# A two-layer attention and expert kernel: first-layer keys as differences of tiles four apart, and a new prologue and first phase

## The chip, the cores and the metric

One core of one Trainium2 chip. The engines are TensorE (PE; PEld is its weight load), VectorE (DVE), ScalarE (ACT), GpSimd (POOL) and SyncE (SP), which issues most DMAs. Each has its own instruction stream and waits on semaphores. The metric is the device time of one execution in microseconds (us), the median of the runs shown.

## The reference, cut to what matters

```python
x = x + tanh(g_xattn[0]) * L0_xattn(layernorm(x), ctx_1024, Wq, bq, Wk, bk, Wv, bv)
x = x + tanh(g_ffn[0])   * L0_ffn(layernorm(x), ...)      # gated cell, one step
x = x + tanh(g_xattn[1]) * L1_xattn(layernorm(x), ctx_1024, mask, ln_t, ln_a, Wq, ..., ln_p)
x = x + tanh(g_ffn[1])   * L1_ffn(layernorm(x), ...)      # 32 experts, top 6, anchors, shared
# L0_xattn: q = x1 @ Wq.T + bq; k = ctx @ Wk.T + bk; v = ctx @ Wv.T + bv
#           softmax(q @ k.T / sqrt(128)) @ v
# L1_xattn: k and v from a = layernorm(ctx) * g + b, scores of masked keys at -1e9
```

There are 1024 queries and 6404 keys of width 128. The result is wanted at close to fp32 accuracy.

## The kernel before

The queries are two halves (`h`) of 512. The keys are 51 tiles of 128 (`NT`), the last with 4 rows, in 13 groups of four (`GRP`, `NG` = 12). After a prologue, `main(ph)` runs over the 51 tiles four times: phases 0 and 1 are layer 0 for the halves 0 and 1, phases 2 and 3 are layer 1. Then `moe()` does the experts. Each engine's order is written by hand: all of them walk the same `i`, and semaphores join them.

Numbers are split into a high fp16 part and a low remainder, so a product is three fp16 matmuls. Tile `t` of layer 0 takes four on PE in `scores` (L1197 to L1200): one with `augw` and `aug` that writes a per-query shift into the PSUM bank `sco[:, c % 4]`, so that no exponent overflows, then key high times query high, high times low, and low times high. PE works three tiles ahead with this. ACT takes the exponential twice (`exps`, L529 fp16 and L530 fp32). DVE (`low_p`, L737) or, for 18 tiles of each of the phases 1 and 2, POOL (L343) subtracts the two for the low part. PE then multiplies with the values in `pv`, 12 matmuls of 128 or 129 columns (L1220 to L1222).

The shift of a half comes from the largest score of each query. For half 0 this is done in the prologue: `first_max` (PE L1105, DVE L677) for all 13 groups. For the next half it is done during the phase before: `max_mm` (PE L1171) into the bank `bk6` and `max_g` (DVE L741), 52 times in a phase; `mx_plan` says at which tile. `shift` turns the maxima into the rows of `aug` by an fp32 matmul with `ones` (L1242), an ACT cast and a DVE subtraction.

The prologue loads the context (`ctx_nat`) in four chunks, splits it (ACT `high` L391, DVE `low` L653), transposes both halves on PE (`turn`, L1061), copies them to `c_key` on ACT (L398), and computes query half 0 and half 1 (`query0`: L1085 with Wq, L1088 with Wk, L1092 for the bias term). It also computes each key's mean by matmuls (`sums`, L1072) and its spread by 51 ACT squares (`spread`, L406), which POOL's `column` turns into scale and offset for layer 1 with a power (L323). In phase 0, one group of four every three tiles, the layer-1 form of the context is made: DVE `prep_rows` (L748), ACT `prep_split` (L536), DVE `prep_low` (L755), PE `turn_h` (L1234) and ACT `prep_out` (L542).

## Time and profile before

| | us |
|---|---|
| three runs | 548.51, 549.39, 548.53 |
| their median | 548.53 |
| the profiled execution | 547.39 |
| its span in the trace | 545.6 |

All times in the trace count from the span's start. The busy time of an engine is the union of its instructions. Matmuls are pipelined: a 128x512 fp16 matmul shows 0.38 us from start to end, but the next one can start after about 0.22. What an instruction costs its engine in a row of equal ones is therefore read from the distance of the starts.

### The profile page before, as it was taken

How to read it: one execution, taken by the hardware profiler on the slowest of the kernel's cores; microseconds unless marked ns; L12 is line 12 of the kernel's file. 1: busy time of each engine (PE TensorE's matmuls, PEld its weight loads, DVE VectorE, ACT ScalarE, POOL GpSimd, SP SyncE). 2: the span in 40 equal slices, each digit the busy share in tenths (PEclk: the TensorE clock that was granted, in tenths of full speed). 3: DMA queues.
4: the chain of work that ended last, by engine and by line, in shares of the span. 5: the costliest groups of instructions: out<-in, count | busy, mean ns of one | idle time of the engine just before them, and what ended most of it. 6: DMA issues, size and time to landing. Idle time of an engine off the chain costs nothing.

```text
span 545.6 us, 11599 instructions
## 1 busy us (share of the span) xinstructions
PE 498.5 (91%) x4669; PEld 324.4 (59%) x4669; DVE 413.5 (76%) x861; ACT 376.3 (69%) x717; POOL 119.0 (22%) x126
## 2 busy tenths in 40 slices
PE   4876899999999999999999999998989997769996
PEld 2642366666667666666667655666667764336664
DVE  4799699899886454887589599868865567997774
ACT  5779877677666675445899955687979965345553
POOL 1005400000001013551000155202000034346554
PEclk9999899999999999999999999999999998999999
DMA  8500000000450000000300000000029600029800
GB/s 304 85 9 0 1 1 2 1 2 1 96 105 2 2 1 1 1 2 1 95 7 2 1 1 1 2 1 2 1 69 215 133 1 0 1 55 205 178 1 19
DMA packets 20677, 21.95 MB, mean 40 GB/s; under 512 B 7980, under 2 KB 13584, under 8 KB 20624
## 3 DMA queue, kind: packets, MB, share of 16 engines
q1 hardware_dynamic: 19904, 20.82, 16.9%
q8 instruction: 36, 0.59, 0.5%
q10 hardware_dynamic: 720, 0.39, 0.3%
q14 instruction: 17, 0.14, 0.1%
HBM read 20.43 MB, written 0.79 MB: 39 GB/s over the span
## 4 chain that ended last, share of the span: by engine, by line
PE 66%; DVE 20%; ACT 9%; issue 2%; POOL 2%; DMA 1%; POOLq 0%; ACTq 0%; DVEq 0%
PE acc L1220 7%; PE acc L1221 6%; PE acc L1222 6%; PE sco L1198 6%; PE sco L1200 6%; PE sco L1199 6%; PE bk L1171 6%; DVE mx L741 4%; ACT h_val L406 4%; PE sco L1197 3%; DVE p_lo L737 3%; DVE mx L677 2%; PE sco L1366 2%; PE sco L1367 2%; PE sco L1365 2%
## 5 line engine op out<-in xcount | busy, mean ns | idle before, releaser
L737 DVE TENSOR_TENSOR p_lo<-p_f,p_hi 128x512 f16<-128x512 f32 x168 | 113.6, 686 | 47.7 <-ACT p_f L530 46.9
L741 DVE TENSOR_REDUCE mx<-bk 128x1 f32<-128x512 f32 (+1 forms) x156 | 98.4, 665 | 20.7 <-PE bk L1171 20.4
L529 ACT ACTIVATE p_hi<-sco 128x512 f16<-128x512 f32 (+1 forms) x102 | 61.4, 602 | 46.5 <-PE sco L1200 45.1
L529 ACT ACTIVATE p_hi<-sco,ck 128x512 f16<-128x512 f32 (+1 forms) x102 | 70.8, 694 | 28.2 <-PE sco L1200 25.4
L1220 PE MATMUL acc<-h_val,p_hi 128*128 128x129 f16 (+1 forms) x408 | 74.5, 219 | 6.9 <-DVE p_lo L737 5.4
L1220 PE MATMUL acc<-c_val,p_hi 128*128 128x129 f16 (+1 forms) x408 | 74.5, 219 | 1.0 <-DVE scr L777 0.6
L1221 PE MATMUL acc<-c_val,p_hi 128*128 128x128 f16 (+1 forms) x408 | 74.5, 220 | 0.0
L1221 PE MATMUL acc<-h_val,p_hi 128*128 128x128 f16 (+1 forms) x408 | 74.4, 220 | 0.0
L1222 PE MATMUL acc<-c_val,p_lo 128*128 128x129 f16 (+1 forms) x408 | 74.4, 219 | 0.0
L1222 PE MATMUL acc<-h_val,p_lo 128*128 128x129 f16 (+1 forms) x408 | 74.3, 219 | 0.0
L364 POOL TENSOR_TENSOR p_lo<-p_f,p_hi 128x512 f16<-128x512 f32 x42 | 48.9, 1164 | 105.1 <-ACT p_hi L583 105.1
L530 ACT ACTIVATE p_f<-sco,ck 128x512 f32<-128x512 f32 (+1 forms) x102 | 70.4, 690 | 0.0
L530 ACT ACTIVATE p_f<-sco 128x512 f32<-128x512 f32 (+1 forms) x102 | 61.1, 599 | 0.0
L343 POOL TENSOR_TENSOR p_lo<-p_f,p_hi 128x512 f16<-128x512 f32 x36 | 41.7, 1160 | 63.4 <-ACT p_f L530 63.4
L1220 PEld LDWEIGHTS acc<-h_val,p_hi 128*128 128x128 f16 (+1 forms) x408 | 39.5, 97 | 21.8 <-DVE p_lo L737 10.6
L1220 PEld LDWEIGHTS acc<-c_val,p_hi 128*128 128x128 f16 (+1 forms) x408 | 39.5, 97 | 12.8 <-DVE p_lo L737 2.1
L1221 PEld LDWEIGHTS acc<-c_val,p_hi 128*128 128x128 f16 (+1 forms) x408 | 39.6, 97 | 11.0
L1221 PEld LDWEIGHTS acc<-h_val,p_hi 128*128 128x128 f16 (+1 forms) x408 | 39.6, 97 | 9.8
L312 POOL TENSOR_TENSOR lnrs<-lnve,mhalf 128x4 f32<-128x4 f32 x10 | 12.9, 1287 | 140.1 <-DVE lnve L634 101.4
L583 ACT CAST p_hi<-p_f 128x512 f16<-128x512 f32 x42 | 25.8, 613 | 22.7 <-DVE p_f L1014 22.7
L1222 PEld LDWEIGHTS acc<-c_val,p_lo 128*128 128x128 f16 (+1 forms) x408 | 40.0, 98 | 0.0
L1222 PEld LDWEIGHTS acc<-h_val,p_lo 128*128 128x128 f16 (+1 forms) x408 | 40.0, 98 | 0.0
(270 smaller groups left out, 1204.4 us busy)
## 6 DMA issues: line engine op xcount, KB each, us to landing
ctx_nat<-in_ctx_dram SPq DMA_DIRECT2D x3, 768.0 KB, 7.1
ctx_nat<-cw_rows SPq DMA_DIRECT2D x2, 1024.0 KB, 14.2
h_val<-cw_rows SPq DMA_DIRECT2D x2, 1024.0 KB, 13.8
ctx_nat<-cw_rows SPq DMA_DIRECT2D x2, 512.0 KB, 6.0
c_val<-cw_rows SPq DMA_DIRECT2D x2, 512.0 KB, 18.8
h_val<-cw_rows SPq DMA_DIRECT2D x2, 512.0 KB, 6.4
h_key<-cw_rows SPq DMA_DIRECT2D x2, 512.0 KB, 19.3
ctx_nat<-in_ctx_dram SPq DMA_DIRECT2D x1, 896.0 KB, 10.7
```

The source lines that it names most:

```text
L343: nc.gpsimd.tensor_tensor(p_lo[:, c % GRP, :], p_f[:, c % GRP, :], p_hi[:, c % GRP, :], ALU.subtract).then_inc(sem("p_low_pool"), 1)
L364: nc.gpsimd.tensor_tensor(p_lo[:, s, :], p_f[:, s, :], p_hi[:, s, :], ALU.subtract).then_inc(sem("hid_lo"), 1)
L529: nc.scalar.activation(p_hi[0:n, s, :], sco[0:n, s, :], ACT.Exp, scale=ATT_SCALE / PROD, bias=away)
L530: nc.scalar.activation(p_f[0:n, s, :], sco[0:n, s, :], ACT.Exp, scale=ATT_SCALE / PROD, bias=away).then_inc(sem("exps"), 1)
L737: V.tensor_tensor(p_lo[0:n, s, :], p_f[0:n, s, :], p_hi[0:n, s, :], ALU.subtract).then_inc(sem("p_low"), 1)
L741: V.reduce_max(mx[:, j, g:g + 1], bank[:, 0:n], axis=AX.X).then_inc(sem("mx"), 1)
L1171: T.matmul(bank[:, 0:n], qs[:, (ph + 1) % 2, j * D:(j + 1) * D], keys[:, 0, g * GRP:min(NT, g * GRP + GRP), :].rearrange("p t d -> p (t d) ...
L1198: T.matmul(sco[:, s, :], kk[:, 0, t, :], q_hi[:, h, :], start=bool(L), stop=False)
L1199: T.matmul(sco[:, s, :], kk[:, 0, t, :], q_lo[:, h, :], start=False, stop=False)
L1220: T.matmul(out, hi, val[:, C_F:C_F + PVW], start=t == 0 and q % 2 == 0, stop=False, skip_group_check=True)
L1221: T.matmul(out[:, 0:D], hi, val[:, C_L:C_L + D], start=False, stop=False, skip_group_check=True)
L1222: last = T.matmul(out, lo, val[:, C_F:C_F + PVW], start=False, stop=t == FULL, skip_group_check=True)
```

## The change

In words, by what each engine does:

- **Keys.** `c_key` holds, for the tiles from 4 on, tile `t` minus tile `t - 4`. PE forms it while it transposes: `turn` multiplies tile `t` by an identity and tile `t - 4` by a negative one (`nid16`) into one PSUM bank. The low half is transposed as four matmuls to fp32, copied by ACT to `k_f`, and POOL subtracts the high half (`k_lo`). There are 28 such units (`TURNS`): 26 of keys and two of weights.
- **Scores.** The bank `sco[:, c % 4]` isn't started anew for each tile in layer 0: tile `t` adds its three products to what tile `t - 4` left there. The shift is added once in each of the four banks. In phase 0 that is one fp32 matmul each with `ones` and `scr` (`first_shift`, L1248), in phase 1 one with `augw` in the first four tiles (L1266). The other 47 tiles of each of the two phases have three score matmuls. The maxima of layer 0 are summed on in PSUM the same way, so `mx_plan` goes through all groups for one quarter of the queries, then the next.
- **Query.** Wq and Wk are multiplied together once (`m0`), so each half needs one 512-column fp32 matmul in place of two. Half 1 moves from the prologue into the tiles 0 to 5 of phase 0.
- **Prologue.** `sums` and `spread` go. DVE takes each key's mean and variance with BN_STATS (`stats`), 8 tiles in the prologue and 43 in phase 0. POOL computes the low half of the values (`v_f`, then `low_v`, for the groups 2 to 12) and of the keys (`k_lo`, 12 groups). ident moves from SP's DMA queue to third place on ACT's; Wk, bq and bk move to the front of SP's, ahead of the context.
- **Phase 0.** POOL takes the low part of 36 tiles (`P0_LOW`) and all 13 `prep_low`; `column` is spread over the phase. `prep_rows` is shared: ACT has the odd groups, DVE the even ones, with another form of instruction. The first maximum matmul of a tile stands ahead of the tile's scores. Every pass of `turn_h` is three groups later.

The core of the diff:

```diff
+        P0_LOW = [t for t in range(4, 49) if t not in (9, 10, 11, 18, 19, 20, 30, 31, 32)]
+        ACT_ROWS = [g for g in range(NG + 1) if g % 2]
+        COL_AT = (8, 17, 29)
...
         def mx_plan(ph, i):
-            if ph == 0 and i < 44:
-                more = range(18, 42, 3)
-                todo = [(i // 4, i % 4)]
...
+            if ph == 0 and 6 <= i < 46:
+                n = [2 if m > 9 and m % 3 == 0 else 1 for m in range(6, 46)]
+                k = sum(n[:i - 6])
+                return k, [((k + m) % (NG + 1), (k + m) // (NG + 1)) for m in range(n[i - 6])]
...
@@ gpsimd
+            for g in range(2, NG + 1):
+                t0, n = span(g)
+                pool.wait_ge(sem(f"in_c{sum(t0 >= hi for _, hi in CHUNKS)}"), 16)
...
+                nc.gpsimd.tensor_scalar(v_f[:, t0:t0 + n, :], ctx_nat[:, t0:t0 + n, :], SPLIT, None, ALU.mult).then_inc(sem("v_f"), 1)
+                if g > 2:
+                    low_v(g - 1)
+            low_v(NG)
+            for g in range(1, NG + 1):
+                t0, n = span(g)
+                pool.wait_ge(sem("ct_out"), UNITS.index(("lo", g)) + 1)
+                nc.gpsimd.tensor_tensor(c_key[:, 1, t0:t0 + n, :], k_f[:, t0:t0 + n, :], c_key[:, 0, t0:t0 + n, :],
+                                        ALU.subtract).then_inc(sem("k_lo"), 1)
...
+            column(0)
+            for t in range(4, 51):
+                if t in P0_LOW:
+                    low_p(t)
+                if t in COL_AT:
+                    column(COL_AT.index(t) + 1)
+                if t % 3 == 2 and 0 <= t // 3 - 3 <= NG:
+                    prep_low(t // 3 - 3)
...
@@ vector
+            def prep_rows(tiles):
...
+                    last = V.scalar_tensor_tensor(ctx_nat[:, t, :], ctx_nat[:, t, :], ck[:, 3, t:t + 1],
+                                                  ck[:, 4, t:t + 1].broadcast_to([128, D]), ALU.mult, ALU.add)
...
@@ tensor
+                for j in range(n):
+                    t, o = t0 + j, out[:, j * D:(j + 1) * D]
...
+                    last = T.matmul(o, c_val[:, t, C_F:C_F + D], ident16[:, :], start=j == 0, stop=False, skip_group_check=True)
+                    last = T.matmul(o, c_val[:, t - GRP, C_F:C_F + D], nid16[:, :], start=False, stop=kind == "hi", skip_group_check=True)
+                    if kind == "lo":
+                        T.matmul(o, c_val[:, t, C_L:C_L + D], ident16[:, :], start=False, stop=False, skip_group_check=True)
+                        last = T.matmul(o, c_val[:, t - GRP, C_L:C_L + D], nid16[:, :], start=False, stop=True, skip_group_check=True)
...
+            def first_shift(t):
+                T.matmul(sco[:, t, :], ones[:, :], scr[:, :, :].rearrange("p t d -> p (t d)"), start=False, stop=True,
+                         skip_group_check=True).then_inc(sem("scores"), 1)
...
-                if L == 0:
-                    T.matmul(sco[:, s, :], augw[:, :], aug[:, ph, :], start=True, stop=False)
-                T.matmul(sco[:, s, :], kk[:, 0, t, :], q_hi[:, h, :], start=bool(L), stop=False)
...
+                if ph == 0 and t % GRP == 0:
+                    pe.wait_ge(sem("k_lo"), t // GRP)
+                if ph == 1 and t < GRP:
...
+                    T.matmul(sco[:, s, :], augw[:, :], aug[:, :], start=True, stop=False, skip_group_check=True)
+                T.matmul(sco[:, s, :], kk[:, 0, t, :], q_hi[:, h, :], start=bool(L) or c < GRP, stop=False, skip_group_check=True)
...
+                if ph == 0 and t % GRP == 0:
+                    if t >= 2 * GRP:
+                        pe.wait_ge(sem("v_lo"), t // GRP - 1)
...
@@ the last maxima are in: PE's way into phase 0
             first_scores(1)
-            shift(0)
+            for u in units(NG + 1):
+                turn(u)
+            pe.wait_ge(sem("dg"), 1)
+            first_shift(0)
             first_scores(2)
+            first_shift(1)
+            first_shift(2)
```

**PE, one tile of phase 0.** Before, from tile 12's scores to the first three value matmuls of that tile's turn:

```order
L1197 MATMUL sco<-aug,augw 128x512
L1198 MATMUL sco<-q_hi,c_key 128x512
L1199 MATMUL sco<-q_lo,c_key 128x512
L1200 MATMUL sco<-q_hi,c_key 128x512
L1171 MATMUL bk<-c_key,q_hi 128x512
L1220 MATMUL acc<-c_val,p_hi 128x129
L1221 MATMUL acc<-c_val,p_hi 128x128
L1222 MATMUL acc<-c_val,p_lo 128x129
```

Now, from the first maximum matmul of a tile with two of them (L1232 is `max_mm`, L1267 to L1269 are the scores, L1298 to L1300 the values):

```order
L1232 MATMUL bk<-c_key,q_hi 128x512
L1267 MATMUL sco<-q_hi,c_key 128x512
L1268 MATMUL sco<-q_lo,c_key 128x512
L1269 MATMUL sco<-q_hi,c_key 128x512
L1298 MATMUL acc<-c_val,p_hi 128x129
L1299 MATMUL acc<-c_val,p_hi 128x128
L1300 MATMUL acc<-c_val,p_lo 128x129
```

The `augw` matmul is gone, and the maximum matmul of the tile comes ahead of the scores.

**POOL, from the prologue into phase 0.** Before (L312 is a layer norm's root, L321 to L331 one `column`):

```order
L312 TENSOR_TENSOR lnrs<-lnve,mhalf 128x4 x2
L321 TENSOR_SCALAR ck<-ck 128x12
L323 TENSOR_TENSOR ck<-ck,mhalf 128x12
L327 TENSOR_TENSOR ck<-ck 128x12
L329 TENSOR_TENSOR ck<-ck 128x12
L331 TENSOR_TENSOR ck<-ck 128x12
```

Now (L357 `low_v`, L372 `k_lo`, L375 a memset, L348 the root for query half 1, L382 to L392 `column(0)`, L403 `low_p`):

```order
L357 TENSOR_TENSOR c_val<-h_val,c_val 128x3x128
L372 TENSOR_TENSOR c_key<-h_key,c_key 128x512 x11
L372 TENSOR_TENSOR c_key<-h_key,c_key 128x384
L375 MEMSET h_val 128x51
L348 TENSOR_TENSOR lnrs<-lnve,mhalf 128x4
L382 TENSOR_SCALAR ck<-ck 128x8
L384 TENSOR_TENSOR ck<-ck,mhalf 128x8
L388 TENSOR_TENSOR ck<-ck 128x8
L390 TENSOR_TENSOR ck<-ck 128x8
L392 TENSOR_TENSOR ck<-ck 128x8
L403 TENSOR_TENSOR p_lo<-p_f,p_hi 128x512 x5
```

Ahead of these rows stand ten more passes of L357 and the eleven of `v_f`. The low parts of the tiles 4 to 8 come only behind all of it.

**DVE, phase 0.** Before, one group of tiles (L737 `low_p`, L741 a maximum, L748 `prep_rows`, L755 `prep_low`):

```order
L737 TENSOR_TENSOR p_lo<-p_f,p_hi 128x512
L741 TENSOR_REDUCE mx<-bk 128x1
L748 TENSOR_SCALAR ctx_nat<-ctx_nat,ck 128x128 x4
L737 TENSOR_TENSOR p_lo<-p_f,p_hi 128x512
L741 TENSOR_REDUCE mx<-bk 128x1
L737 TENSOR_TENSOR p_lo<-p_f,p_hi 128x512
L741 TENSOR_REDUCE mx<-bk 128x1
L755 TENSOR_TENSOR h_val<-ctx_nat,h_val 128x4x128
```

Now, at the tiles 17 and 18, with the start of 19 (L819 a maximum, L815 `low_p`, L732 and L735 `stats`, L826 `prep_rows`):

```order
L819 TENSOR_REDUCE mx<-bk 128x1
L815 TENSOR_TENSOR p_lo<-p_f,p_hi 128x512
L732 BN_STATS kst<-ctx_nat 128x6
L735 BN_AGGR ck<-kst 128x2
L826 SCALAR_TENSOR_TENSOR ctx_nat<-ctx_nat,ck 128x128 x2
L819 TENSOR_REDUCE mx<-bk 128x1
L815 TENSOR_TENSOR p_lo<-p_f,p_hi 128x512
L732 BN_STATS kst<-ctx_nat 128x6
L735 BN_AGGR ck<-kst 128x2
L826 SCALAR_TENSOR_TENSOR ctx_nat<-ctx_nat,ck 128x128
L819 TENSOR_REDUCE mx<-bk 128x1 x2
```

The maximum stands ahead of the low part, which most tiles no longer have here; the statistics are new.

## Rows read from the trace of the kernel before

**Rows 1.** Busy time by stage: prologue, phases 0, 1 and 2.
```profile
core 0: us, PE busy (x) PEld busy (x) DVE busy (x) ACT busy (x) POOL busy (x), PEclk, DMA share, GB/s
0.00:63.50 63.50, 43.47 (x318) 23.68 (x318) 47.29 (x84) 46.48 (x138) 16.20 (x35) 0.97 0.31 86
63.50:164.20 100.70, 98.61 (x971) 65.30 (x971) 90.64 (x191) 73.68 (x133) 1.11 (x5) 1.00 0.14 28
164.20:267.60 103.40, 102.58 (x931) 67.24 (x932) 67.40 (x136) 63.23 (x116) 23.72 (x21) 1.00 0.01 1
267.60:365.10 97.50, 94.11 (x883) 61.39 (x883) 77.17 (x157) 77.51 (x136) 23.55 (x20) 1.00 0.06 15
```
**Rows 2.** Timeline of PE, phase 0: start, length, line, tiles, count.
```profile
122.58 0.38 PE L1197 MATMUL sco<-aug,augw 128*128 128x512 bf16 x1
122.80 0.38 PE L1198 MATMUL sco<-q_hi,c_key 128*128 128x512 f16 x1
...
124.80 0.61 PE L1234 MATMUL bk<-ident,h_val 128*128 128x128 f16 x8
125.24 0.38 PE L1197 MATMUL sco<-aug,augw 128*128 128x512 bf16 x1
...
127.00 0.38 PE L1197 MATMUL sco<-aug,augw 128*128 128x512 bf16 x1
...
128.76 0.38 PE L1197 MATMUL sco<-aug,augw 128*128 128x512 bf16 x1
```
**Rows 3.** Timeline of PE: two tiles' starts in phase 1, two in phase 2.
```profile
227.53 0.38 PE L1197 MATMUL sco<-aug,augw 128*128 128x512 bf16 x1
...
229.78 0.38 PE L1197 MATMUL sco<-aug,augw 128*128 128x512 bf16 x1
...
331.29 0.38 PE L1198 MATMUL sco<-q_hi,h_key 128*128 128x512 f16 x1
...
333.36 0.38 PE L1198 MATMUL sco<-q_hi,h_key 128*128 128x512 f16 x1
```
**Rows 4.** Timeline of DVE, prologue: its first and last maxima.
```profile
17.74 2.36 DVE L677 TENSOR_REDUCE mx<-sco 128x2 f32<-128x1024 f32 x2 [1.57 <-PE sco L1105]
...
54.76 1.29 DVE L677 TENSOR_REDUCE mx<-sco 128x2 f32<-128x520 f32 x2
```
**Rows 5.** Groups of ACT, 36 to 60 us.
```profile
L406 ACT ACTIVATE h_val<-ctx_nat,ck 128x128 f16<-128x128 f32 x51 | 19.7, 394 | 0.0
```
**Rows 6.** Timeline of PE, prologue.
```profile
16.64 1.91 PE L1105 MATMUL sco<-c_key,q_hi 128*128 128x512 f16 x4
...
47.11 1.12 PE L1085 MATMUL bk<-opT,wT 128*128 128x512 f32 x2 [0.39 <-ACT opT L415]
...
57.86 1.86 PE L1242 MATMUL bk<-scr,ones 128*128 128x512 f32 x2
...
63.53 0.23 PE L1220 MATMUL acc<-c_val,p_hi 128*128 128x129 f16 x1 [0.40 <-DVE p_lo L737]
```
**Rows 7.** Busy time and granted clock, 55.9 to 59.3 us, columns as in rows 1.
```profile
55.90:59.30 3.40, 3.40 (x8) 1.11 (x7) 1.73 (x9) 3.40 (x19) 1.00 (x4) 0.51 0.00 0
```
**Rows 8.** POOL: one group of the page, one row of the timeline.
```profile
L343 POOL TENSOR_TENSOR p_lo<-p_f,p_hi 128x512 f16<-128x512 f32 x36 | 41.7, 1160 | 63.4 <-ACT p_f L530 63.4
...
60.37 2.74 POOL L323 TENSOR_TENSOR ck<-ck,mhalf 128x15 f32<-128x15 f32 x1
```
**Rows 9.** Timeline of DVE and POOL at 477 us.
```profile
477.29 0.29 DVE L981 TENSOR_TENSOR gt<-gt 128x128 f32<-128x128 f32 x1
...
477.46 1.15 POOL L364 TENSOR_TENSOR p_lo<-p_f,p_hi 128x512 f16<-128x512 f32 x1 [2.46 <-ACT p_hi L583]
477.62 1.14 DVE L983 TENSOR_TENSOR gt<-gt 128x128 f32<-128x128 f32 x1
```
**Rows 10.** DMA issues: count, KB, us from issue to landing.
```profile
p_f<-in_L_xattn_Wq_dram ACTq DMA_DIRECT2D x1, 64.0 KB, 4.8
...
cols<-in_L_xattn_bq_dram ACTq DMA_DIRECT2D x1, 0.5 KB, 7.4
```

547 lines of the change are left out of this document (285 added, 262 removed).

## The prediction

> **What bounds the kernel now.** I read the busy times by stage first [rows 1]. In phase 0 PE is busy 98.6 of 100.7 us and in phase 1 102.6 of 103.4, so both last as long as PE's own instructions take; DVE follows in phase 0 with 90.6, and nobody else is near. In the prologue no engine is full: PE 43.5, DVE 47.3, ACT 46.5 of 63.5 us. There it is a chain: DVE's first maxima start at 17.74 and the last starts at 54.76, 1.29 long, so they end at 56.05 [rows 4]; the first value matmul follows at 63.53 [rows 6]. ACT's 51 squares (19.7 us, and about as many accumulator reads) [rows 5] run beside these maxima.
>
> The single tile shows the price of what goes. A 512-column fp16 matmul holds PE 122.80 - 122.58 = 0.216 us. A phase-0 tile with one maximum takes 128.76 - 127.00 = 1.76 us, and one with two maxima and a `turn_h` takes 125.24 - 122.58 = 2.66 [rows 2]. The 12 value matmuls are thus 1.76 - 5 x 0.216 = 0.68. PE's own work in the larger tile is four scores and two maxima, 6 x 0.216 = 1.30, with 0.68 and with 0.44 for `turn_h` (124.80 to 125.24) 2.42, so 0.24 of it is waiting.
>
> The sum is made against the profiled execution, 547.39 us. The median is 548.53, 1.14 more, and I carry that over.
>
> **Phase 1: -9.5.** 47 of 51 tiles lose one matmul; the first four keep it. There is a template for what is left, since phase 2 already has three score matmuls and the same maxima. In the 18 tiles with three maxima, a tile takes 229.78 - 227.53 = 2.25 us in phase 1 and 333.36 - 331.29 = 2.07 in phase 2 [rows 3], 0.18 less rather than 0.216, as DVE's maxima come near. That is 18 x 0.18 = 3.2. The other 29 are bounded by PE alone: 29 x 0.216 = 6.3. Sum 9.5. PE can't gain more than 47 x 0.216 = 10.2. Where PE has less to do between two steps of `mid`, a wait may show: phase 2 has 97.5 - 94.1 = 3.4 us of idle PE against 0.8 in phase 1 [rows 1], but it also splits the expert weights, which phase 1 doesn't. So I take 8 to 10.2.
>
> **Phase 0: -6.5.** The same 47 tiles: -10.2. Query half 1 comes in: four fp32 transposes, one 512-column fp32 matmul (about 1.0, the first of the pair in [rows 6] at full clock is 1.12 with its drain) and eight small ones, together about 2.6. DVE gets lighter: 36 low parts and 13 `prep_low` leave it, against 43 statistics and half of `prep_rows`. A tile with two maxima still waits: both use one bank, and the second matmul now stands behind three scores (0.65) while matmul, drain and DVE's reduction need about 1.1, a wait of 0.3 to 0.4 where it was 0.24 to 0.4. There are 12 such tiles for 8 before: +1. ACT gets 24 `prep_rows` instructions, 24 x 0.39 = 9.4 us at the length of a square of the same size [rows 5], and some copies: 73.7 + 11 = 85 of the 94 us that remain [rows 1], no bound. Sum -10.2 + 2.6 + 1 = -6.6, taken as -6.5.
>
> POOL is new as a link of each tile. It works 1.16 us for a low part [rows 8]; per three tiles three of these and one `prep_low`, 4.6 us, against PE's 3 x 1.33 + 4 x 0.216 + 0.44 + 0.35 = 5.6. The three later `column` passes hold it 3 to 4 us each (the power of 15 columns alone 2.74 [rows 8]), and the tiles just behind each are left to DVE, so I let it cost nothing. It decides from 5.6 us per three tiles. Range of the phase: -8.5 to 0.
>
> **Prologue: -5.5.** Step by step, from the rows:
> - The start. Everything on PE, ACT's identity casts too, now waits for ident, third on ACT's queue. Before, the second there (64 KB, issued at 1.2) took 4.8 us to land and the third (0.5 KB, at 1.7) 7.4 [rows 10]. So ident lands between 6.5 and 9, later than before. Against that the query path has one fp32 matmul and one copy less. With ident at 7.4 I get: casts and first split to 8.9, copies to 9.8, the fp32 matmul at half speed (1.86 [rows 6]) to 11.9, the second key unit and its copy to 13.3, the query's copy to 14.0, the first two maximum matmuls to 15. DVE's first maximum starts 2.7 earlier.
> - The maxima themselves stay: 24 of about 1.13 (2.36 for two with their end [rows 4]) and two of 0.62, 28.4 us. Of the other 38.3 - 28.4 = 9.9 us between their start and end, two splits of the low half, the mask's arithmetic, a normalisation and a low query go; a layer norm's statistics and small things remain, which I put at 2.0. That would end at 15 + 28.4 + 2.0 = 45.5. But PE is slow at first: four 512-column matmuls took 1.91 us at 16.64 [rows 6], twice the 0.216 each, and in the first rows of `TURNS` PE has two or three units between two maxima (about 0.9 us for eight 128-column matmuls at that speed). I count 3.3 us of waiting for DVE there, and 1.4 in the rows with a high and a low unit (1.35 + 0.86 us on PE at full clock against DVE's 2.27). The maxima end at 50.2, 5.9 earlier.
> - From there to the first value matmul it was 63.53 - 56.05 = 7.5. The new path on PE is two score triples, 28 matmuls of 0.057, four fp32 matmuls of 0.95 and two more triples: 1.3 + 1.6 + 3.8 + 1.3 = 8.0 from the last group's first half at 49.5, so 57.5 to 58. I take 58.0, 5.5 earlier.
> - POOL's backlog. 11 `v_f`, 11 `low_v` and 12 `k_lo` at 1.16 are 39.4 us from about 10, so 49.5; the last `k_lo` waits for PE's last unit at 52.4 anyway and ends at 54.5. A root, a memset and `column(0)`, which waits for DVE at tile 2, put the low part of tile 4 at about 64.6. PE, with query half 1 in between, wants it at 64.5. It just fits. `v_f` has one input and no row of its own; I take the 1.16 of the two-input form. Less would free POOL and gain nothing, since `k_lo` waits for PE; for more, see rival 2.
>
> The range of the prologue is -1 to -8.
>
> **Two rules of the Trainium skill.** A DVE instruction with both inputs in SBUF took 1.14 us where its like took 0.29: it started inside a POOL subtraction and ended with it [rows 9]. The Trainium skill, "SBUF — State Buffer", section "Who interferes with whom", states that such a DVE instruction contends with a GpSimd one that reads SBUF, through a shared read interface; by that rule, the trace agrees. ident on ACT's queue: the second and third transfers there landed late while SP's large ones ran [rows 10]. The Trainium skill, "DMA: Bandwidth & Descriptors", section "Queues, rings and completion order", states that an engine of the DMA takes its rows in turn, packet by packet; that agrees with these landings and speaks against the new place of ident.
>
> **The rivals.**
> 1. *PE becomes the bound of the prologue.* Granted clock 0.51 between 55.9 and 59.3 [rows 7] is the 1.2 GHz level, and the fp32 pair there took 1.86 instead of 1.12 [rows 6]. PE had been waiting for DVE ahead of that. If the four new fp32 matmuls and the last units meet that level, the 8.0 us on PE grow by up to 8; with a late ident the prologue gives -1 to +3. Price 5 to 7: 532 to 535. Against it: PE has 28 units more and waits less.
> 2. *POOL becomes the bound at the start of phase 0 or behind a `column`.* If `v_f` takes 1.5 times my price, or tile 4's low part is 5 us late, and each column costs 2: 527 + 5 to 15, so 532 to 542.
> 3. *Slower than before.* POOL and DVE block each other in phase 0: DVE's `prep_rows` and its own low parts have both inputs in SBUF. If each of POOL's instructions waits for one of DVE's, 0.6 us more, it takes 4 x 1.76 = 7.0 per three tiles instead of 4.6. From 5.6 on PE waits; at 7.0 over 15 such triples the phase is 21 us longer, and the whole gain is gone: 548 to 552. Against it: most of DVE's time there is maxima from PSUM, and maxima beside POOL's low parts in phase 1 kept 2.25 a tile [rows 3].
> 4. *It doesn't do what it says.* If summing on in PSUM needed the shift or a fresh start again, or the third product held PE longer, only the prologue would be gained: 543. The trace has sums of three products in one bank at 0.216 each, so I give it little.
> 5. *Better.* The double maxima overlap fully and PE isn't late in the prologue: 547.39 + 1.14 - 8 - 8.5 - 10 = 522 and below.
>
> **How the numbers follow.** 547.39 - 5.5 - 6.5 - 9.5 = 525.9 for a profiled execution; with 1.14, 527.0. Chances: the forecast (522 to 532) 0.66, rival 1 0.12, rival 2 0.11, rival 3 0.04, rival 4 0.02, rival 5 0.05. The range 521 to 536 takes in the forecast, rival 1 and the lower half of rival 2, about 0.83. A measurement of this kernel tells about 0.2% (1.1 us) from no change; faster by more 0.95, within it 0.01, slower 0.04.
>
> **What would show it.** In the changed kernel's trace: the first value matmul at 57.5 to 58.5, DVE's last first-maximum ending at about 50; from there to the first value matmul 7.5 us at granted clock 1.00; phase 0 in 94 us with idle PE under 4 and single-maximum tiles of 1.55; phase 1 in 94 with the three-maxima tiles at 2.07; POOL's subtractions at 1.16 and PE waiting for them less than 2 us in all. Waits of `pv` for POOL's `p_lo` above 5 us, DVE instructions of 1.1 us where 0.3 is normal, or clock 0.5 beyond 22 us would prove me wrong, as would a change in the phases 2, 3 or the experts, which keep their instructions.

## The result, and the profile after

The changed kernel takes 543.27 us as the median of 20 runs (539.35 to 547.55), against 548.53 before in the runs shown above and 548.51 in the 20 runs beside it: the ratio is 0.9898, 95% interval 0.9878 to 0.9919. It is faster, by 1.0%, and the predicted 527.0 and its range of 521 to 536 are missed. The profiled execution took 539.35 us with a span of 537.6; it is the fastest of the 20. The runs lie in two groups: ten from 539.35 to 542.29 with a mean granted clock of 0.989 to 0.991, ten from 544.26 to 547.55 with 0.981 to 0.987, the slowest of which the ratio leaves out, as it lies over 1.5% above the fastest.

Busy time by stage of the changed kernel, columns as in [rows 1]: prologue, phases 0 to 3, the experts, and a stretch in them.

```profile
core 0: us, PE busy (x) PEld busy (x) DVE busy (x) ACT busy (x) POOL busy (x), PEclk, DMA share, GB/s
0.00:56.90 56.90, 44.73 (x400) 30.08 (x401) 41.26 (x82) 28.32 (x50) 45.92 (x52) 0.97 0.33 96
56.90:163.30 106.40, 93.86 (x948) 62.58 (x946) 82.11 (x215) 81.97 (x157) 69.91 (x70) 1.00 0.05 11
163.30:258.10 94.80, 93.18 (x883) 61.41 (x884) 67.09 (x136) 62.31 (x115) 23.74 (x21) 1.00 0.10 19
258.10:355.70 97.60, 94.16 (x884) 61.48 (x885) 77.20 (x157) 77.71 (x137) 23.58 (x20) 1.00 0.06 15
355.70:430.10 74.40, 70.23 (x777) 51.15 (x777) 50.52 (x133) 64.05 (x102) 2.76 (x2) 1.00 0.37 78
430.10:537.50 107.40, 90.84 (x791) 56.17 (x790) 80.38 (x163) 51.43 (x97) 51.64 (x44) 0.97 0.28 59
445.30:452.10 6.80, 5.75 (x25) 3.13 (x26) 3.68 (x7) 5.09 (x11) 3.02 (x3) 0.50 0.01 2
```

Beside [rows 1] the prologue is 6.6 us shorter and phase 1 8.6, phases 2 and 3 are the same, and **phase 0 is 5.7 us longer**, though PE's busy time in it fell from 98.6 to 93.9. The experts, whose instructions are unchanged, take 107.4 us for 106.0, with 6.8 us at the lower clock level (0.50) where the kernel before had 3.4. Sum: -6.6 + 5.7 - 8.6 + 1.4 = -8.1, and the profiled times differ by 539.35 - 547.39 = -8.0.

Who PE waits for in phase 0 of the changed kernel (total us, times, longest):

```profile
PE bk L1232 <- DVE mx L819: 5.2, 9, 1.8
PE bk L1312 <- POOL h_val L398: 2.9, 2, 1.6
PE acc L1298 <- POOL p_lo L403: 1.1, 2, 0.7
PE bk L1318 <- DVE scr L924: 1.0, 1, 1.0
```

L1232 is the maximum's matmul, which waits until DVE has read the bank; L1312 is `turn_h`, which waits for POOL's `prep_low`. Measured tile by tile against its own instructions (0.216 us a 512-column matmul, 0.68 for the values, 0.44 for `turn_h`), phase 0 has 90.1 us of work and 16.3 of waiting. The worst place, tiles 10 to 12, in the timelines of DVE, POOL and PE of the changed kernel:

```profile
79.52 0.25 DVE L735 BATCH_NORM_AGGREGATE ck<-kst 128x2 f32<-128x6 f32 x2
79.68 1.60 DVE L826 SCALAR_TENSOR_TENSOR ctx_nat<-ctx_nat,ck 128x128 f32<-128x128 f32 x2
81.20 0.68 DVE L819 TENSOR_REDUCE mx<-bk 128x1 f32<-128x512 f32 x1
...
82.47 0.32 DVE L826 SCALAR_TENSOR_TENSOR ctx_nat<-ctx_nat,ck 128x128 f32<-128x128 f32 x1
```
```profile
76.13 1.16 POOL L398 TENSOR_TENSOR h_val<-ctx_nat,h_val 128x512 f16<-128x512 f32 x1
77.24 3.89 POOL L403 TENSOR_TENSOR p_lo<-p_f,p_hi 128x512 f16<-128x512 f32 x3
81.09 1.20 POOL L398 TENSOR_TENSOR h_val<-ctx_nat,h_val 128x512 f16<-128x512 f32 x1
```
```profile
79.15 0.39 PE L1232 MATMUL bk<-c_key,q_hi 128*128 128x512 f16 x1 [0.40 <-DVE mx L819]
...
81.93 0.39 PE L1232 MATMUL bk<-c_key,q_hi 128*128 128x512 f16 x1 [1.75 <-DVE mx L819]
```

Two `prep_rows` instructions of DVE (L826), 0.32 us each where nothing is beside them (82.47), take 1.60 here: the second starts inside POOL's third low part, which ends at 81.13, and ends 0.15 after it. The maximum whose bank PE needs stands behind them on DVE, starts at 81.20 instead of about 80.3, and PE waits 1.75 us. Of the 27 rows 13 are longer than 0.4 us, and those 13 are 7.2 us longer than 0.34 each.

The other place is the column. POOL and then PE of the changed kernel:

```profile
90.65 2.92 POOL L384 TENSOR_TENSOR ck<-ck,mhalf 128x16 f32<-128x16 f32 x1
93.64 0.76 POOL L388 TENSOR_TENSOR ck<-ck 128x16 f32<-128x16 f32 x1
...
95.02 2.27 POOL L398 TENSOR_TENSOR h_val<-ctx_nat,h_val 128x512 f16<-128x512 f32 x2
```
```profile
96.23 0.62 PE L1312 MATMUL bk<-ident,h_val 128*128 128x128 f16 x8 [1.36 <-POOL h_val L398]
```

`prep_low` stands behind a `column` of 4.7 us, two of them run back to back at 95.02, and `turn_h` is late. So far this is one trace. The experiments ask which of the two it is, and how much each costs.

### The profile page after: what moved, and what is told of

Its sections match the earlier page's. It is cut to its first block, busy times and chain, and to the rows that moved or that the text cites. A ratio compares the mean times of both kernels' runs of the same rounds, so it can differ in the third digit from the quotient of the medians.

```text
span 537.6 us, 11717 instructions
## 1 busy us (share of the span) xinstructions
PE 487.0 (91%) x4680; PEld 322.9 (60%) x4680; DVE 398.6 (74%) x882; ACT 365.8 (68%) x653; POOL 217.5 (40%) x208
## 4 chain that ended last, share of the span: by engine, by line
PE 65%; DVE 21%; ACT 5%; POOL 4%; issue 3%; DMA 1%; SPq 0%; POOLq 0%; ACTq 0%; DVEq 0%
PE acc L1298 7%; PE acc L1299 6%; PE acc L1300 6%; PE bk L1232 6%; PE sco L1267 5%; PE sco L1269 5%; PE sco L1268 5%; DVE mx L770 4%; DVE mx L819 4%; DVE p_lo L815 2%; ACT p_hi L587 2%; PE sco L1444 2%; PE sco L1445 2%; PE sco L1446 2%; PE bk L1456 1%
## 5 line engine op out<-in xcount | busy, mean ns | idle before, releaser
L815 DVE TENSOR_TENSOR p_lo<-p_f,p_hi 128x512 f16<-128x512 f32 x132 | 89.2, 691 | 48.8 <-ACT p_f L588 48.4
L819 DVE TENSOR_REDUCE mx<-bk 128x1 f32<-128x512 f32 (+1 forms) x156 | 98.5, 666 | 26.6 <-PE bk L1232 26.2
L403 POOL TENSOR_TENSOR p_lo<-p_f,p_hi 128x512 f16<-128x512 f32 x72 | 83.8, 1169 | 79.1 <-ACT p_f L588 78.9
L436 POOL TENSOR_TENSOR p_lo<-p_f,p_hi 128x512 f16<-128x512 f32 x42 | 48.9, 1165 | 106.5 <-ACT p_hi L663 106.5
L1298 PE MATMUL acc<-h_val,p_hi 128*128 128x129 f16 (+1 forms) x408 | 74.5, 220 | 6.9 <-DVE p_lo L815 5.4
L1298 PE MATMUL acc<-c_val,p_hi 128*128 128x129 f16 (+1 forms) x408 | 74.5, 219 | 3.4 <-DVE p_lo L815 1.3
L1299 PE MATMUL acc<-c_val,p_hi 128*128 128x128 f16 (+1 forms) x408 | 74.5, 220 | 0.0
L1300 PE MATMUL acc<-c_val,p_lo 128*128 128x129 f16 (+1 forms) x408 | 74.4, 219 | 0.0
L1300 PE MATMUL acc<-h_val,p_lo 128*128 128x129 f16 (+1 forms) x408 | 74.3, 219 | 0.0
L1298 PEld LDWEIGHTS acc<-h_val,p_hi 128*128 128x128 f16 (+1 forms) x408 | 39.5, 97 | 21.8 <-DVE p_lo L815 10.6
L348 POOL TENSOR_TENSOR lnrs<-lnve,mhalf 128x4 f32<-128x4 f32 x10 | 12.9, 1289 | 97.0 <-DVE lnve L714 60.5
L1298 PEld LDWEIGHTS acc<-c_val,p_hi 128*128 128x128 f16 (+1 forms) x408 | 39.5, 97 | 15.5 <-DVE p_lo L815 3.3
L1299 PEld LDWEIGHTS acc<-c_val,p_hi 128*128 128x128 f16 (+1 forms) x408 | 39.6, 97 | 10.7 <-issue 0.3
L1300 PEld LDWEIGHTS acc<-c_val,p_lo 128*128 128x128 f16 (+1 forms) x408 | 40.0, 98 | 0.0
L1300 PEld LDWEIGHTS acc<-h_val,p_lo 128*128 128x128 f16 (+1 forms) x408 | 40.0, 98 | 0.0
```

Of the source, the lines that this page charges most:

```text
L403: nc.gpsimd.tensor_tensor(p_lo[:, c % GRP, :], p_f[:, c % GRP, :], p_hi[:, c % GRP, :], ALU.subtract).then_inc(sem("p_low_pool"), 1)
L436: nc.gpsimd.tensor_tensor(p_lo[:, s, :], p_f[:, s, :], p_hi[:, s, :], ALU.subtract).then_inc(sem("hid_lo"), 1)
L815: V.tensor_tensor(p_lo[0:n, s, :], p_f[0:n, s, :], p_hi[0:n, s, :], ALU.subtract).then_inc(sem("p_low"), 1)
L819: V.reduce_max(mx[:, j, g:g + 1], bank[:, 0:n], axis=AX.X).then_inc(sem("mx"), 1)
L1298: T.matmul(out, hi, val[:, C_F:C_F + PVW], start=t == 0 and q % 2 == 0, stop=False, skip_group_check=True)
L1299: T.matmul(out[:, 0:D], hi, val[:, C_L:C_L + D], start=False, stop=False, skip_group_check=True)
```

## The experiments

My theories after the trace: **A**, the columns stand in front of `prep_low`; **B**, DVE's instructions are held by POOL's; **C**, ScalarE (5.1 to 5.4 us of work in three tiles of 5.5) is the bound. Only phase 0 is compared, from its first value matmul to that of phase 1, since phases 1 to 3 took the same in all the runs (94.8, 97.5, 74.5). In some profiled runs PE's clock was at its lower level for 3.4 us within phase 0. Such a stretch lengthens the tiles it meets: by 1.66 us at both places in e16, which is the changed kernel unaltered, and by 1.66 in e1, e3, e7 and e14. "Net" takes off 1.66 for each (1.48 in e8, as measured there). Each row is one profile; outside its two stretches e16 took the same as the first profile of this kernel in every tile, within 0.06 us, so differences of some tenths can be read.

| run | phase 0 | stretches at 1.2 GHz in it | net |
|---|---|---|---|
| changed kernel | 106.4 | 0 | 106.4 |
| e1 low first | 106.6 | 1 | 104.9 |
| e2 no power | 108.8 | 1 | 107.1 |
| e3 one input | 107.7 | 1 | 106.0 |
| e4 low on DVE | 114.2 | 0 | 114.2 |
| e5 rows short | 104.1 | 0 | 104.1 |
| e6 max spread | 111.9 | 3 | about 107 |
| e7 second max first | 108.1 | 1 | 106.4 |
| e8 tail on DVE | 108.5 | 1 | 107.1 |
| e9 rows out | 102.2 | 0 | 102.2 |
| e10 rows out, low first | 100.7 | 0 | 100.7 |
| e11 out late | 110.0 | 1 | 108.4 |
| e12 out late, low first | 108.7 | 0 | 108.7 |
| e13 rows on POOL | 104.6 | 0 | 104.6 |
| e14 rows on ACT | 105.4 | 1 | 103.7 |
| e15 rows shared | 101.3 | 0 | 101.3 |
| e16 changed again | 109.7 | 2 | 106.4 |

**e1: `prep_low` ahead of `column`.**

```diff
-                if t in COL_AT:
-                    column(COL_AT.index(t) + 1)
                 if t % 3 == 2 and 0 <= t // 3 - 3 <= NG:
                     prep_low(t // 3 - 3)
+                if t in COL_AT:
+                    column(COL_AT.index(t) + 1)
```

> GpSimd takes prep_low ahead of column in the tiles where both stand. Phase 0 of the changed kernel is 106.4 us, 16.3 of it beyond PE's work. Theory A (the columns stand in front of the low part that turn_h waits for: L1312 waits 2.9 us, and ScalarE's prep_out and exponentials are late behind it): the wait of L1312 falls from 2.9 to under 0.5 us and phase 0 comes to 101 to 103 us. Rival B (VectorE and GpSimd hold each other up, by VectorE's instructions with two inputs): phase 0 stays at 105 to 107, since no instruction of either engine is gone.

The wait of L1312 is gone as A says, and tiles 18 and 30 lose 1.0 and 1.6 us. Yet the phase gains only 1.5 net: the waits for DVE's maxima rise from 5.2 (9 times) to 6.2 (10 times), most in tiles 32 and 35. At 104.9 neither range on record holds; it is nearer to B's.

**e2: the column made cheap.** The power of the three later columns is a multiplication.

```diff
-                nc.gpsimd.tensor_tensor(ck[:, 3, lo:hi], ck[:, 2, lo:hi], mhalf[:, lo:hi], ALU.pow)
+                nc.gpsimd.tensor_tensor(ck[:, 3, lo:hi], ck[:, 2, lo:hi], mhalf[:, lo:hi], ALU.pow if c == 0 else ALU.mult)
```

> Left out: the power in columns 1 to 3 (a multiplication in its place), so the second layer's keys are scaled wrongly; the instructions keep their number and order. Theory A: each column is some 2.5 us shorter on GpSimd, three make 7.5 us of GpSimd's time, and phase 0 falls by 3 to 5 us, to 101.5 to 103.5. Rival B: only what GpSimd's reads block is gained, under 1 us.

The run that speaks most clearly against A. Six microseconds of POOL's time are gone (69.9 to 63.9 us busy) and the phase is 0.7 us longer. Waits of PE, then DVE, then POOL in that run:

```profile
PE bk L1232 <- DVE mx L819: 8.2, 10, 2.3
PE acc L1298 <- POOL p_lo L403: 1.1, 2, 0.7
```
```profile
93.68 2.17 DVE L826 SCALAR_TENSOR_TENSOR ctx_nat<-ctx_nat,ck 128x128 f32<-128x128 f32 x2
95.77 0.68 DVE L819 TENSOR_REDUCE mx<-bk 128x1 f32<-128x512 f32 x1
```
```profile
93.38 2.32 POOL L398 TENSOR_TENSOR h_val<-ctx_nat,h_val 128x512 f16<-128x512 f32 x2
```

`turn_h` no longer waits at all. But POOL's two subtractions now come while DVE scales its rows, and two rows take 2.17 us, until 95.85, where POOL's end at 95.70. In the changed kernel the same two rows ran beside the power (L384, 90.65 to 93.57) and were not held:

```profile
92.55 0.58 DVE L826 SCALAR_TENSOR_TENSOR ctx_nat<-ctx_nat,ck 128x128 f32<-128x128 f32 x2
```

A slow POOL instruction that holds nobody was replaced by a fast one and by wide ones that hold DVE. 17 rows are now longer than 0.4 us, by 10.5 us together.

**e3: rows with one tensor as input.**

```diff
-                    last = V.scalar_tensor_tensor(ctx_nat[:, t, :], ctx_nat[:, t, :], ck[:, 3, t:t + 1],
-                                                  ck[:, 4, t:t + 1].broadcast_to([128, D]), ALU.mult, ALU.add)
+                    last = V.tensor_scalar(ctx_nat[:, t, :], ctx_nat[:, t, :], ck[:, 3, t:t + 1],
+                                           ck[:, 4, t:t + 1], ALU.mult, ALU.add)
```

> VectorE's 27 scaled rows (L826) are a tensor_scalar with two columns, with one tensor as input in place of two. They take 15.7 us now, 602 ns each (median 347, the longest 1237). Rival B: the mean falls to 0.3 us or less, GpSimd's low parts beside them are shorter too, and phase 0 falls by 3 to 6 us, to 100.5 to 103.5. Theory A: the mean falls, but phase 0 by less than 1 us, as VectorE has idle time in most tiles (16.9 us ahead of its maxima).

0.4 us less, and not for the reason A gives: the rows are held as before (572 ns in the mean for 602). By tile, DVE, phase 0 of this run (min/median/max ns):

```profile
L732 DVE BATCH_NORM_STATS2 kst<-ctx_nat x42: 260/282/289, 63.4 to 122.2; 128x6 f32<-128x128 f32 x42
L826 DVE TENSOR_SCALAR ctx_nat<-ctx_nat,ck x27: 314/341/1190, 70.7 to 149.6; 128x128 f32<-128x128 f32 x27
```

The statistics (L732) read the same tiles from SBUF and are never held, 289 ns at most. A row with two columns beside its tensor is held, up to 1190. So B's wording, two tensors as input, is too narrow. Whether the two columns bring the hold or this form of instruction does, no run separates: a held row of this form ends 0.08 us after POOL's instruction, where the 128-column rows of the changed kernel end 0.15 after it, so it gets through its 128 columns in less time.

**e4: all low parts on DVE.**

```diff
-        P0_LOW = [t for t in range(4, 49) if t not in (9, 10, 11, 18, 19, 20, 30, 31, 32)]
+        P0_LOW = []
```

> All low parts of the first phase's probabilities on VectorE, where 36 of 51 are GpSimd's. GpSimd then only has columns and prep_low. VectorE's busy time in the phase is 82.1 us of 106.4; 36 more low parts at 0.5 to 0.72 us (L815) add 18 to 26 us and take it to 100 to 108. Theory A: the waits for GpSimd (L1312 2.9, L1298 1.1) go and waits for VectorE's maxima and low parts come: phase 0 104 to 110 us. Rival B: with GpSimd quiet VectorE's instructions all take their short times (rows 0.35, low parts 0.5), so its busy time stays under 95 us, and phase 0 is 98 to 103.

114.2 us, above even theory A's upper end. DVE's busy time is 96.6 us. With POOL quieter the rows take 399 ns in the mean (602 before; two are still held, up to 1248, beside `prep_low`), as B says, but 36 more low parts at 0.72 outweigh it. Keeping them on POOL was right.

**e5: rows one element wide.**

```diff
-                    last = V.scalar_tensor_tensor(ctx_nat[:, t, :], ctx_nat[:, t, :], ck[:, 3, t:t + 1],
-                                                  ck[:, 4, t:t + 1].broadcast_to([128, D]), ALU.mult, ALU.add)
+                    last = V.scalar_tensor_tensor(ctx_nat[:, t, 0:1], ctx_nat[:, t, 0:1], ck[:, 3, t:t + 1],
+                                                  ck[:, 4, t:t + 1], ALU.mult, ALU.add)
```

> Left out: VectorE scales one element of each of its 27 rows in place of 128, so the second layer's keys are wrong; the instructions keep number and order. In the changed kernel's trace 11 of these 27 rows took 0.55 to 1.24 us in place of 0.32 to 0.35, and each of the 11 ended 0.13 us after an instruction of GpSimd (L403 or L398) had ended. Theory B (a row that meets a low part of GpSimd's is held until that has ended, and the maximum behind it is late for TensorE): with short rows tile 11's 2.5 us and tile 24's 1.0 us beyond work go for the most part and phase 0 falls from 106.4 to 101 to 103.5. Rival A (columns and the order of GpSimd's work alone): tiles 18 and 30 keep their 1.5 and 1.75 us, and phase 0 falls by less than 1.5 us. Rival C (ScalarE, 5.1 to 5.4 us of work in three tiles of 5.5, is the bound): no change, under 0.5 us.

2.3 us gained, outside all three ranges on record, and tile 11 keeps 2.3 of its 2.5. DVE at that tile:

```profile
80.40 1.41 DVE L826 SCALAR_TENSOR_TENSOR ctx_nat<-ctx_nat,ck 128x1 f32<-128x1 f32 x2
...
83.00 0.19 DVE L826 SCALAR_TENSOR_TENSOR ctx_nat<-ctx_nat,ck 128x1 f32<-128x1 f32 x1
```

An instruction on one column, 0.19 us by itself, is held too: the second ends at 81.81, POOL's at 81.79. So the hold is a wait for POOL's instruction to end and not a sharing of bandwidth. Tile 24, on the other hand, loses the whole 1.0 us that it had beyond its work. DVE and PE there in the changed kernel, then DVE in e5:

```profile
107.34 1.15 DVE L826 SCALAR_TENSOR_TENSOR ctx_nat<-ctx_nat,ck 128x128 f32<-128x128 f32 x1
109.15 0.39 PE L1232 MATMUL bk<-c_key,q_hi 128*128 128x512 f16 x1 [0.83 <-DVE mx L819]
```
```profile
107.14 0.18 DVE L826 SCALAR_TENSOR_TENSOR ctx_nat<-ctx_nat,ck 128x1 f32<-128x1 f32 x1
```

In the changed kernel the row starts 0.15 after a low part of POOL (107.19) and is held; in e5 it starts 0.10 ahead of the next one (107.24) and isn't, and PE has no wait there. That tile shows the price of a hold by itself.

**e9 and e10: rows left out, alone and with e1's order.** A memset of one column stands for each row.

```diff
-                    last = V.scalar_tensor_tensor(ctx_nat[:, t, :], ...)
+                    last = V.memset(ctx_nat[:, t, 0:1], 0.0)
```

> Left out: VectorE's 27 scaled rows; a memset of one column stands for each, so the second layer's keys are wrong. With rows one element wide the rows were still held (10 of 27, the longest pair 1.41 us), so the hold does not depend on the row's size. Theory B (an instruction of VectorE with tensors from SBUF waits until the low part that GpSimd is at has ended, and delays the maximum behind it): a memset reads nothing and is not held; the 7.2 us by which 13 rows are longer than 0.34 us are gone, tiles 11 and 24 lose their 2.5 and 1.0 us, and phase 0 falls from 106.4 to 101.5 to 103 (a halving of TensorE's clock for 3.4 us in the phase, which some runs have, adds 1.5 to 1.7). Rival A (only the order on GpSimd): 105 to 106.

> Left out as before: VectorE's rows; and GpSimd takes prep_low ahead of column. The two causes are told apart by whether they add: prep_low first alone took 1.5 and 1.0 us from tiles 18 and 30 but 1.3 came back elsewhere, mostly in tiles 32 and 35, as maxima that waited behind held rows. Theory: without rows nothing comes back, and phase 0 is 2.0 to 2.8 us below the run with rows left out alone: 99 to 101. Rival (ScalarE, 5.0 to 5.4 us in three tiles, is next): the gain of the two together is under 1 us more than that of one.

Both came out within the numbers of B. Waits in e9, then in e10:

```profile
PE bk L1311 <- POOL h_val L398: 3.1, 2, 1.7
PE bk L1231 <- DVE mx L819: 0.9, 3, 0.4
```
```profile
PE acc L1297 <- POOL p_lo L403: 1.7, 3, 0.7
PE bk L1231 <- DVE mx L819: 1.3, 5, 0.4
```

Without the rows the waits for maxima fall from 5.2 to 0.9 us and the phase from 106.4 to 102.2: the rows cost **4.2 us**. That is the hold and the rows' own time on DVE together, since e9 takes away both. Tile 24 gives 1.0 of it, the hold alone (e5). Tile 11 gives 1.5, of which about 1.0 is hold (1.60 for two rows that take 0.6 unheld). Tile 17 gives 0.5 though its rows (92.55) weren't held: they stand between the tile's two maxima. The other 1.2, in pieces of at most 0.4, are not told apart. With `prep_low` first 1.5 more goes (100.7), a little less than the 2.0 expected and the same as in e1, so the two causes add: tiles 18 and 30 give back 1.2 and 1.9 us, and tiles 19, 20, 32 and 35, behind the columns, take 1.6.

**e6 to e8: three other places.** PE's second maximum behind the value matmuls and the next tile's behind its scores (e6); DVE's second maximum ahead of statistics and rows (e7); the last four low parts off POOL (e8).

```diff
-                    n = (0 if ph else 1), (2 if ph else len(todo))
+                    n = (0 if ph or i % 3 == 1 and i > 9 else 1), (2 if ph else 1)
```
```diff
+                        if len(todo) > 1:
+                            max_g(k + 1, *todo[1], b6, 512 if todo[1][0] < NG else TAILW)
                         if stats_due(i):
                             stats(stats_due(i))
                         if rows_due(i) and rows_due(i)[0] // GRP not in ACT_ROWS:
                             prep_rows(rows_due(i))
-                        if len(todo) > 1:
-                            max_g(k + 1, *todo[1], b6, 512 if todo[1][0] < NG else TAILW)
```
```diff
-        P0_LOW = [t for t in range(4, 49) if t not in (9, 10, 11, 18, 19, 20, 30, 31, 32)]
+        P0_LOW = [t for t in range(4, 45) if t not in (9, 10, 11, 18, 19, 20, 30, 31, 32)]
```

> TensorE's second maximum of a tile stands behind the value matmuls in place of ahead of them, and the next tile's maximum behind its scores, so that two maxima in the one bank are never nearer than about 0.9 us. The twelve two-maxima tiles take 0.3 to 0.55 us more than their work now, 4.7 us in all. Theory: that is the bank's turn-round (a maximum of 0.66 us and two crossings between engines) and 3 to 5 us of phase 0 go, to 101.5 to 103.5. Rival: ScalarE's 5.1 to 5.4 us per three tiles are next, and only 1 us or less is gained.

> VectorE reads the second maximum of a tile ahead of its statistics and rows, in place of behind them; TensorE's order is kept. If what stands between the two maxima on VectorE delays the second, tiles 17, 23, 29 and 41 (0.5 to 0.9 us beyond work, where the other two-maxima tiles have 0.3) fall to 0.3 and phase 0 by 0.5 to 2 us. If the held rows count only where they stand ahead of the first maximum, nothing changes: 106 to 106.8. It could lose: VectorE waits at the second maximum for TensorE (0.3 to 0.5 us in each of twelve tiles) with its rows behind that, up to 3 us more.

> The low parts of tiles 45 to 48 are VectorE's in place of GpSimd's, so GpSimd is quiet while VectorE makes the first phase's shift for the second half. In the changed kernel's trace two instructions of 128x4 elements in that chain (L920, L921) took 0.67 and 0.84 us, where such ones take 0.16, and tiles 46 and 47 have 2.0 us beyond their work. Theory B: with GpSimd quiet the two take 0.16 each and tiles 46 and 47 together lose 1.0 to 1.5 us; phase 0 105 to 105.5. Rival: the four low parts at 0.68 us on VectorE stand in the same chain and take it back: no change or up to 1 us more.

None gains net. In e6 a triple of tiles without a stall still has about 0.3 us of waiting, only in another tile: the spacing of 0.9 us that is left is under the 0.87 + 0.31 = 1.2 for which a maximum holds the bank. In e7 tiles 24 and 46 gain 1.0 and 1.2 us and tiles 25, 26, 43 and 44 lose 2.6: DVE stands at the second maximum with its rows behind it, as the third possibility on record said. In e8 the two short instructions of the shift (L920, L921; 0.67 and 0.84 us) fall to 0.16 us each, as B expects; tile 46 gains 1.05 and tiles 44 and 47 lose 1.7, since the low parts are in the same chain. Here B is right on the cause and wrong on the price.

**e11 and e12: `prep_out` one tile later on ScalarE, and with e1's order.**

```diff
-                        if i % 3 == 2 and 0 <= i // 3 - 4 <= NG:
-                            prep_out(i // 3 - 4)
+                        if i % 3 == 0 and 0 <= i // 3 - 5 < NG:
+                            prep_out(i // 3 - 5)
+                        if i == 50:
+                            prep_out(NG)
```

> ScalarE copies the turned keys (prep_out) one tile later in its order, behind the exponentials that wait behind it now. In the changed kernel ScalarE sits idle 11.7 us in phase 0 for TensorE's turn_h (L618 behind L1312), 0.54 us even in the tiles without a stall, and has 5.1 to 5.4 us of work in three tiles of 5.5. Theory C (ScalarE's lead is lost there, and low parts and rows come late from it): the idle time ahead of L618 falls under 2 us and phase 0 by 1 to 3 us, to 103.5 to 105.5. Rival: ScalarE has slack before TensorE needs its probabilities (three tiles), and nothing changes: 106 to 106.8.

ScalarE's idle time ahead of L618 falls from 11.6 to 0.5 us, and the phase is 2 us longer. Who ScalarE waits for in e11:

```profile
ACT h_val L610 <- DVE ctx_nat L828: 14.2, 7, 4.6
```

It had idled for PE, and now it idles for DVE's rows, which are held a little longer (668 ns in the mean for 602). ScalarE's idle time was no cause.

> Both of the reorderings that keep all work: prep_out one tile later on ScalarE, and prep_low ahead of column on GpSimd. If each removes its own wait, phase 0 comes to 102 to 104 and the whole to 3 to 4 us under the changed kernel, 539 to 541 us as the median of runs; ratio to the kernel before 0.983 to 0.988. If the held rows take it back, phase 0 stays at 105 and the ratio at 0.99.

Timed: 543.85 us median of nine runs, ratio 0.9955 (0.992 to 0.999), and phase 0 108.7. Both numbers on record are missed: two reorderings of which neither removes a hold make the phase 2.3 us longer than in the changed kernel.

**e13 to e15: the rows on another engine, all work kept.** e13 puts DVE's 27 rows on POOL (and four low parts on DVE for it), e14 puts them on ScalarE, e15 shares them out; all three with `prep_low` first.

```diff
+            def pool_rows(tiles):
...
+                for t in tiles:
+                    last = nc.gpsimd.tensor_scalar(ctx_nat[:, t, :], ctx_nat[:, t, :], ck[:, 3, t:t + 1], ck[:, 4, t:t + 1], ALU.mult, ALU.add)
...
             for t in range(4, 51):
+                if rows_due(t + 1) and rows_due(t + 1)[0] // GRP not in ACT_ROWS:
...
+                    pool_rows(rows_due(t + 1))
...
-        ACT_ROWS = [g for g in range(NG + 1) if g % 2]
+        ACT_ROWS = [g for g in range(NG + 1) if g % 2 or g in (0, 4, 8)]          # e15
-        ... if t not in (9, 10, 11, 18, 19, 20, 30, 31, 32)]
+        ... if t not in (9, 10, 11, 18, 19, 20, 23, 30, 31, 32, 35, 42)]          # e15
```

> All work is kept: GpSimd scales VectorE's 27 rows itself (a tensor_scalar of 128x128 with two columns, one tile ahead of where VectorE did it), VectorE takes the low parts of tiles 6, 24, 36 and 42 for it, and prep_low stands ahead of column. No row of VectorE is left to be held. Estimate for a row on GpSimd: 0.4 to 0.5 us, from 1.49 us for 128x512 (L365) and 0.26 for 128x16 (L382), so 27 make 11 to 13 us less 4.6 for four low parts. Theory B: phase 0 comes to 101 to 103.5 us, near the 100.7 of the run without rows. Rival D (GpSimd becomes the bound: 6.4 us in the three tiles that have four rows, against 5.5): 105 to 109.

> All work is kept: ScalarE scales all 51 rows (24 now) and prep_low stands ahead of column. ScalarE has 5.1 to 5.4 us of work in three tiles of 5.5 now, with 1.8 rows in them on average; all four rows add 0.8 to 0.9 us on average. Theory B with ScalarE as the next bound: the holds on VectorE go (4.2 us), but three tiles need 5.9 to 6.1 us of ScalarE from tile 5 to 43: phase 0 104 to 107. Rival: ScalarE's idle time ahead of L618 (11.6 us) takes the rows, and phase 0 is 101 to 103.

e13: 104.6 us. A row on POOL takes 515 ns, POOL works 79.9 us of the phase, and PE waits for low parts more than for maxima:

```profile
PE acc L1307 <- POOL p_lo L403: 5.3, 5, 1.7
PE bk L1241 <- DVE mx L830: 1.9, 5, 1.0
```

e14: 105.4, and 103.7 net, ScalarE busy 90.8 us, and both kinds of wait stay small but spread over many tiles. e13 fell between its two ranges; e14 lies in its first as it ran, and between the two net. That the phase got shorter with 8.9 us more for ScalarE to do (82.0 before) speaks against theory C. Where they are late differs: POOL beside the columns, ScalarE in the long run of groups with rows.

> All work is kept: VectorE's rows are shared out, groups 0, 4 and 8 (those beside a column) to ScalarE, groups 2, 6, 10 and 12 to GpSimd, VectorE takes the low parts of tiles 23, 35 and 42, and prep_low stands ahead of column. With all rows on GpSimd phase 0 was 104.6 us, of which tiles 3, 20, 23 and 32 had 6.6 beyond work, where rows and a column came together; with all rows on ScalarE it was 105.4, 1.45 of that a halved clock. Theory (each alone becomes the bound, shared out neither does): phase 0 102 to 103.5, the median of all runs 538 to 540 us, ratio to the kernel before 0.980 to 0.986. Rival (between five engines any place is late in turn): phase 0 104 to 106, ratio 0.987 to 0.990 as for the changed kernel.

Phase 0 of e15, in the busy times and the waits:

```profile
59.70:161.00 101.30, 94.15 (x949) 62.38 (x948) 72.10 (x191) 85.45 (x169) 75.00 (x82) 1.00 0.05 11
```
```profile
PE acc L1307 <- POOL p_lo L403: 1.7, 3, 0.8
PE bk L1241 <- DVE mx L830: 1.0, 4, 0.4
```

101.3 us with all work done, against 100.7 where the rows were left out. The median of five runs is **535.60 us** (534.55 to 537.67), ratio 0.977 (0.9747 to 0.9794), better than the 538 to 540 on record and faster than both kernels. The changed kernel on the same chip:

> The changed kernel as it is, beside it on the same chip: its runs fall again in two groups, near 541 us and near 545.5, phase 0 is 106 to 108 us, ratio 0.988 to 0.992.

It gave 543.97 us (540.20 to 546.74, eight runs), ratio 0.9907 (0.9871 to 0.9943), so e15 is 8.4 us under it. 5.1 of that is phase 0 net. Where the other 3.3 are can't be read from one profile of each; part of what separates the runs of one kernel is PE's clock. Stretches of e16's profiled run: the prologue, then three at the lower level.

```profile
0.00:61.40 61.40, 48.74 (x400) 32.89 (x401) 41.67 (x83) 28.40 (x50) 46.02 (x52) 0.94 0.31 89
...
39.30:42.70 3.40, 3.40 (x27) 2.86 (x26) 1.97 (x2) 0.74 (x2) 3.40 (x4) 0.50 0.02 5
100.70:104.10 3.40, 3.40 (x21) 2.30 (x22) 1.89 (x5) 2.35 (x4) 1.31 (x2) 0.50 0.00 0
128.00:131.40 3.40, 3.40 (x23) 2.30 (x22) 1.55 (x3) 2.61 (x5) 1.43 (x2) 0.50 0.00 0
```

This run is the slowest of its eight: span 544.9 for 537.6. Its first value matmul is at 61.4 instead of 56.9, and phase 0 takes 109.7 instead of 106.4, outside the 106 to 108 on record. The two stretches in phase 0 begin when PE comes out of its two waits for `prep_low`:

```profile
100.68 1.03 PE L1312 MATMUL bk<-ident,h_val 128*128 128x128 f16 x8 [1.37 <-POOL h_val L398]
101.93 0.63 PE L1267 MATMUL sco<-q_hi,c_key 128*128 128x512 f16 x1
```

The first profiled run had the same waits and no such stretch, so it happens in some executions only. e15's five runs have a mean clock of 0.989 to 0.993 and lie within 3.1 us, where four of e16's eight had 0.984. That its shorter waits are the reason is possible and not shown, and five runs are few.

## Why the prediction was wrong

**Phase 1, -9.5: right.** It came to -8.6, within 8 to 10.2. The three-maxima tiles take 2.07 us as foretold (starts of L1232, PE, phase 1 after, beside [rows 3]):

```profile
218.09 0.38 PE L1232 MATMUL bk<-h_key,qm 128*128 128x512 f16 x1
...
220.17 0.38 PE L1232 MATMUL bk<-h_key,qm 128*128 128x512 f16 x1
```

The 0.9 missing is idle PE, 1.6 us for 0.8, the small cost of `mid` that the bound had allowed for.

**Prologue, -5.5: right in the profiled run, -6.6.** The last first-maximum ended at 49.7 (50.2 foretold) and the first value matmul came at 56.94 (57.5 to 58.5). One step was off without harm: `v_f` took 1.47 us each and not the 1.16 I took, 3.4 us more for eleven.

```profile
L365 POOL TENSOR_SCALAR h_val<-ctx_nat 128x512 f32<-128x512 f32 (+1 forms) x11 | 16.1, 1468 | 4.1 <-DMA ctx_nat<-in_ctx_dram 4.1
```

POOL still idled 5.6 us at 63.17 for DVE's mask, and the low part of tile 4 started at 63.90 for 64.6. What I did not foresee is the spread: 61.4 in e16, with two stretches at 1.2 GHz in the prologue for one. DVE in the changed kernel, then in e16:

```profile
38.62 7.07 DVE L770 TENSOR_REDUCE mx<-sco 128x2 f32<-128x1024 f32 x6 [0.21 <-PE sco L1198]
```
```profile
43.12 7.08 DVE L770 TENSOR_REDUCE mx<-sco 128x2 f32<-128x1024 f32 x6 [1.85 <-PE sco L1198]
```

The maxima are 4.5 us late by then and end at 54.2 instead of 49.7. Rival 1 had the right kind of loss in the wrong place: it put it on the last units and the four new fp32 matmuls, and those ran at full clock in both profiles.

**Phase 0, -6.5: wrong, +5.7. This is the step that failed**, by 12.2 us. The subtraction of matmuls was sound: PE's own work is 90.1 us, and 94 with idle under 4 followed if nobody was late. Idle was 16.3. The terms that were missing or put at nothing, by run:

- *DVE's rows: 4.2 us* (106.4 to 102.2 in e9), of which about 2.0, in tiles 11 and 24, are the hold by POOL's subtractions, about 0.5 the rows' own time ahead of a maximum in tile 17, and the rest is not told apart. I had costed `prep_rows` as DVE's load alone, and DVE had room over the phase. I had even read such a hold [rows 9] and made it rival 3, but turned it round: POOL was to wait for DVE, 0.6 us on each of its instructions, with 21 us in all at stake, and I dismissed it since most of DVE's time is maxima from PSUM. In truth 47 of POOL's 49 wide subtractions in the phase kept their 1.16 us or nearly (1.21 at most; two took 1.61) and DVE waited, and the price was not in the held instruction but in the maximum queued behind it. The Trainium skill, "SBUF — State Buffer", section "Who interferes with whom", states that an instruction of VectorE with both inputs in SBUF and one of GpSimd that reads SBUF contend for a shared read interface. The traces agree for POOL's subtractions (a row of up to 1.24 us for 0.32), and not for its power, which reads SBUF too: two rows inside it took 0.58. e3 shows a `tensor_scalar` with one tensor and two columns held just as much.
- *"I let it cost nothing": the column, 1.5 us* (102.2 to 100.7 in e10), and the same with the rows in (e1). I had looked at who takes the low parts behind a column and not at `prep_low`, which stands behind it too and has `turn_h` waiting. Of rival 2, which priced a column at 2 us each, this is a quarter.
- *The remaining 6.7 us over 94* were not run apart, so their causes are argued and not shown; they are read tile by tile in e10, whose waits are 10.7 us (the parts are each rounded): the bank's turn-round in tiles with two maxima, 0.3 each, some 3.5 (foretold, within the 4); the shift for half 1 and what follows it, tiles 46, 47 and 50, 3.2; tiles 2 and 3 with query half 1, 1.1; tiles 10 and 11, 1.4, where a low part of DVE is itself held (1.14); the tiles behind the two later columns (18 to 20, 32 and 35), 1.7 beyond that. Apart from the first I had put all of these at nothing.

**From the profile to the median, +1.14: wrong.** The profiled execution was the fastest of 20, 3.9 us under their median. So the sum for the profiled execution misses by 539.35 - 525.9 = 13.5: 12.2 from phase 0, 0.9 from phase 1, 1.4 from the experts, whose slow stretch was 6.8 us instead of 3.4, less 1.1 in the prologue. The other 2.8 lie between that execution and the median, and go with the mean granted clock of the runs (0.989 to 0.991 in the ten below 543 us, 0.981 to 0.987 in the ten above).

Rivals 4 and 5 did not occur. That rival 4's figure, 543, is the measured one is chance: it has phases 0 and 1 gain nothing, and they came to +5.7 and -8.6. The chance of 0.95 for faster was borne out; the range was too narrow because the terms above, but for the prologue's, are all of one sign.

## What to carry to other kernels

When a change moves elementwise work to GpSimd, list every VectorE instruction that will run beside it and reads two operands from SBUF (a column may count as one, as e3's rows suggest), and then what is queued behind each on VectorE: the hold is as long as what remains of GpSimd's instruction, and its price is the wait of whoever needs the next result. Changes that left the held rows on VectorE moved the waits (e2, e7, e11, e12). Sharing the rows between ScalarE and GpSimd, with `prep_low` ahead of the column, made phase 0 5.1 us shorter with all work kept (e15; 8.4 in the median of the whole). Put the link that a third engine waits for ahead of bookkeeping on the same queue, and check an in-order engine's load per period, not over the stage.

## What the runs showed of the hardware that I had not expected

- A held VectorE instruction ends soon after GpSimd's, and how soon goes by what it still has to do: 0.15 us after it for rows of 128 columns, 0.02 for rows of one column (e5), 0.08 for e3's `tensor_scalar`, 0.55 for a low part of 512. So it seems to do its own pass only when GpSimd's instruction is over.
- It also goes the other way. Two of the 49 wide subtractions of GpSimd in phase 0 took 1.61 us in place of 1.16 (one is the first of the three at 77.24), and both had started inside a VectorE instruction with two inputs in SBUF. L388 took 0.76 us beside a low part of VectorE's, 0.21 alone.
- Not held: the statistics (289 ns at most of 42), a memset (0.07), an instruction with one input from PSUM and one from SBUF (L1100 in the experts, 0.69 us each in all 32 that started inside a wide subtraction of GpSimd's), and rows beside GpSimd's power of 16 columns, which lasted 2.92 us (0.58 for two rows).
- On GpSimd a `tensor_scalar` of 128x512 in fp32 took 1.47 us, longer than a two-input subtraction of the same size at 1.16; one of 128x128 with two columns 0.49 to 0.52.
- TensorE's clock was at its 1.2 GHz level for 3.4 us at a time, at other places in other executions of one kernel: right behind a wait of 1.4 us in e16, and not behind the same wait in the first profile. Ahead of the experts the execution of 539.35 us had one such stretch and that of 546.74 us four; in phase 0 the tiles that a stretch met took 1.66 us longer.
